# Second bias as one rounded product with stacked parts, the router's split in VectorE's wait for the roots, the prefix transposed ahead of up block 3

## The chip, the cores and the metric

The kernel runs on the 8 cores of one Trainium2 chip. Each core computes 512 of the 4 x 1024 tokens (128 channels), and all cores run the same program. The time is that of the device in microseconds, for the slowest core. Engines: PE is TensorE (PEld its weight loads), DVE VectorE, ACT ScalarE, POOL GpSimd, SP SyncE, which issues most loads.

## The reference, cut to what matters

```python
xn = layernorm(x)
out = x + rwkv_block(xn) + moe(xn)

def rwkv_block(x):                       # time mixing, then channel mixing
    h = ln(x, ln1); hx = shift(h)        # shift: the token before
    k, v = mix_k(h, hx) @ att_kw.T, mix_v(h, hx) @ att_vw.T
    sr = sigmoid(mix_r(h, hx) @ att_rw.T)
    x = x + (sr * wkv_scan(decay, first, k, v)) @ att_ow.T    # scan over time
    h = ln(x, ln2); hx = shift(h)
    kk = relu(mix_k2(h, hx) @ f_kw.T) ** 2
    return x + sigmoid(mix_r2(h, hx) @ f_rw.T) * (kk @ f_vw.T)

def moe(x):                              # 8 experts, top 2, hidden 512
    probs = softmax(x @ Wr.T); w = top2_normalised(probs)     # w: token x expert
    for e in range(8):
        y = gelu(x @ W1[e].T + b1[e]) @ W2[e].T + b2[e]
        out = out + y * w[:, e]
```

The scan runs over 1024 tokens of a sequence; a core owns one half of it. Every core also works through the first half's keys and values (the "prefix", x_pre) for the state with which its own half begins.

## The kernel before

**Tiles.** A core holds its 512 tokens as four tiles of 128 tokens x 128 channels (names with _tok), or turned, channels on partitions, as 128 x 512. TensorE turns a tile by a product with the identity. All experts run over all tokens, and w_tok, the weight of token and expert (zero for most), scales each expert's output.

**Experts.** `up(e)` makes the hidden layer of expert e in four blocks of 128 channels, each 128 x 512 in one of three PSUM banks. A block is three passes (`split_mm`): an operand in f32 is split into a rounded part (type f32r, `_hi`) and the rest (`_lo`), and hi x hi, lo x hi and hi x lo are summed. ScalarE rounds W1 (`round_w1(e)`), VectorE subtracts for the rest (`split_w1(e)`), ScalarE applies GELU with the first bias (`gelu(e)`). `down(e)` is 16 plain f32 products of 128 x 128 x 128 (each is two passes in the trace) into one of two banks. VectorE's `take_y(e)` adds them, times w_tok, to acc (four steps, y_taken).

**Second bias.** b2 is added for all experts at once: w_tok is turned (four transposes into 8 x 128 each), ScalarE copies it to wT, TensorE multiplies the four pieces of wT by b2_sb (8 x 128) into bank A[1], and VectorE adds that to acc (acc_ready).

**Router.** wr_parts holds the router's weights, rounded and rest, made by VectorE. Logits are eight small products. VectorE picks the best two; GpSimd raises e to their gap (`ed`); VectorE makes the shares and w_tok from it.

**Order.** Each engine has one queue, written out by hand, and semaphores hold them together. On TensorE: warm-up products, turning of the own tokens, blocks 0 to 2 of up(0), logits, turning of z_tok (own tokens, second normalisation) when norm_zm is there, block 3 of up(0), turning of zp_tok (prefix) when norm_zp is there, up(1), keys and values, down(0), blocks 0 to 2 of up(2), down(1), the other keys and values, block 3 of up(2), turning of w_tok, up(3), bias product, down(2), up(4), down(3), output projection (`attention_out`, waits for rw_ready), up(5), down(4), up(6), `turn_h2`, down(5), up(7), gate, channel mixing and down(6), down(7). On VectorE the routing, the scans and `take_y` alternate; rw is what the output projection needs, o_ps says that it is done, x1 is the sum behind it. On GpSimd: constants, decay, three powers (rp for the prefix's normalisation, ed, r2). All loads but small_sb are issued by SP in one queue; the program's order is that of their use.

A[0] to A[2] are the three banks for everything but experts.

Of the kernel before, what the change touches and what calls it, by code (L numbers as in the profile page):

```python
# [5 lines left out]
P = 128  # L6
BATCH, TIME, CH = 4, 1024, 128
# [21 lines left out]
G_BUFS = 3  # L29
PRE_N = TOK - 1  # L30
# [3 lines left out]
def build(nc, x_own, x_pre, small, kvr, mats, b2, w12, out):  # L34
# [3 lines left out]
    with ExitStack() as ctx:  # L38
# [9 lines left out]
        b2_sb = sb("b2_sb", [EXP, CH])  # L48
        fk_hi, fk_lo = sb("fk_hi", [P, HID], f32r), sb("fk_lo", [P, HID], f32r)
        w_sb = sb("w_sb", [P, EXP, 2, HID])  # L50
        w1_hi, w1_lo = sb("w1_hi", [P, EXP, HID], f32r), sb("w1_lo", [P, EXP, HID], f32r)
# [29 lines left out]
        share2, share, w_tok = (sb(n, [P, NT, EXP]) for n in ("share2", "share", "w_tok"))  # L81
        wT = sb("wT", [EXP, TOK])
# [32 lines left out]
        def vec(col):  # L115
# [29 lines left out]
        logit_ps, logit_sb, gap_ready, ed_ready, w_ready, wT_ps, wT_sb, b2_ps, acc_ready = (  # L145
            sem(n) for n in ("logit_ps", "logit_sb", "gap_ready", "ed_ready", "w_ready", "wT_ps", "wT_sb", "b2_ps",
# [26 lines left out]
        def _(sp):  # L173
# [8 lines left out]
            sp.dma_start(b2_sb[:], b2).then_inc(b2_in, 16)  # L182
            sp.dma_start(w_sb[:, 2, 1, :], w12[2, 1]).then_inc(w2_in[2], 16)
            for e in range(3, EXP):
                sp.dma_start(w_sb[:, e, 0, :], w12[e, 0]).then_inc(w1_in[e], 16)
                sp.dma_start(w_sb[:, e, 1, :], w12[e, 1]).then_inc(w2_in[e], 16)
                if e == 4:
                    sp.dma_start(mats_sb[:], mats).then_inc(mats_in, 16)
# [6 lines left out]
        def _(pe):  # L195
# [12 lines left out]
            def up(e, ms=range(HC)):  # L208
                pe.wait_ge(w1_split, e + 1)
                for m in ms:  # L210
# [4 lines left out]
                    split_mm(H[i % 3][:], w1_hi[:, e, cols], w1_lo[:, e, cols], x_hi[:], x_lo[:]).then_inc(up_done, 1)  # L215
# [57 lines left out]
            up(0, range(3, HC))  # L273
            pe.wait_ge(norm_zp, 1)
            turn(A[2], zp_tok, range(NT)).then_inc(zpT_ps, 1)
            up(1)
# [25 lines left out]
            for n in range(NT):  # L302
                last = nc.tensor.transpose(tile(A[0], n)[0:EXP, :], w_tok[:, n, :], ident[:])
            last.then_inc(wT_ps, 1)
            up(3)
            pe.wait_ge(rt_ready, 2)
            pe.wait_ge(wT_sb, 1)
            pe.wait_ge(b2_in, 16)
            for n in range(NT):
                last = mm(tile(A[1], n), wT[:, n * P:(n + 1) * P], b2_sb[:], start=True, stop=True)  # L310
            last.then_inc(b2_ps, 1)
# [62 lines left out]
        def _(act):  # L374
# [68 lines left out]
            A_(wT[:], A[0][0:EXP, :], ACT.Copy).then_inc(wT_sb, 1)  # L443
# [19 lines left out]
        def _(dve):  # L463
# [300 lines left out]
```

## Time and profile before

| | |
|---|---|
| median of 3 runs | 83.99 us (82.39 to 91.86) |
| the profiled execution | 82.43 us |
| its span, slowest core (core 5) | 80.6 us |
| spans of the other cores | 79.8 to 80.3 us |
| granted TensorE clock, mean of every core | 1.000 |
| PE busy | 75.1 us (93%) |
| DVE busy | 59.2 us (74%) |
| ACT busy | 44.4 us (55%) |
| POOL busy | 6.2 us (8%) |

The span runs from the first to the last instruction of a core. The profiled execution's own time is 1.8 us above it. The busy share is an average over stages that have different limits; what releases an engine at each place is in the timeline and in the chain of work that ended last.

### The profile page before, as it was taken

To read this page: it belongs to the slowest core of one execution; us is meant where nothing else is said; L and a number is where in the kernel's file an instruction comes from. 1 tells how busy PE (TensorE), PEld (TensorE's weight loads), DVE (VectorE), ACT (ScalarE), POOL (GpSimd) and SP (SyncE) were. 2 spreads that over 40 slices of the span, in tenths; PEclk is the share of its full clock that TensorE was granted. 3 is DMA by queue.
4 is the path that set the end of the run, shared out by engine and by line. 5 is a ranking of instruction groups with operands and counts; after the bars stand their busy time and mean duration, and the time that the engine had idled before them with its cause. 6 is when DMAs were issued, how large, how long until landed. Compare 5 with 4: busy or idle time off the path is not lost.

```text
span 80.6 us, 1326 instructions; the slowest of 8 cores (79.8 to 80.6 us)
## 1 busy us (share of the span) xinstructions
PE 75.1 (93%) x476; PEld 61.8 (77%) x476; DVE 59.2 (74%) x162; ACT 44.4 (55%) x73; POOL 6.2 (8%) x25
## 2 busy tenths in 40 slices
PE   2977989989999999999999999999999999999980
PEld 1313667555998976879989988998998889999970
DVE  3068979996999929999999999684199934660940
ACT  4219992999965987990079109607923981500000
POOL 6230050000000700000000001400000000000000
DMA  1979799999700000000000000000000000000022
GB/s 25 255 169 300 268 310 312 311 316 258 262 8 0 0 0 0 0 0 0 0 4 8 0 0 0 0 0 0 8 0 0 0 0 0 0 0 8 0 69 65
DMA packets 3623, 5.96 MB, mean 74 GB/s; under 512 B 536, under 2 KB 1184, under 8 KB 3616
## 3 DMA queue, kind: packets, MB, share of 16 engines
q1 hardware_dynamic: 3472, 5.84, 25.2%
q8 instruction: 4, 0.07, 0.3%
q10 hardware_dynamic: 144, 0.03, 0.3%
q14 instruction: 3, 0.02, 0.1%
HBM read 5.60 MB, written 0.26 MB: 73 GB/s over the span
## 4 chain that ended last, share of the span: by engine, by line
PE 80%; DVE 7%; DMA 5%; ACT 3%; issue 1%; ACTq 0%
PE ps_y L228 33%; PE ps_h L199 8%; PE ps_h L201 8%; PE ps_h L200 7%; DMA x_tok<-x_own 5%; PE ps_a L352 4%; PE ps_a L228 2%; PE ps_a L205 2%; DVE xn_tok L528 1%; PE ps_a L310 1%; PE ps_a L199 1%; PE ps_a L200 1%; PE ps_a L201 1%; PE ps_a L319 1%; PE ps_a L333 1%
## 5 line engine op out<-in xcount | busy, mean ns | idle before, releaser
L390 ACT ACTIVATE g<-ps_h,small_sb 128x512 f32<-128x512 f32 x32 | 21.1, 690 | 14.5 <-PE ps_h L201 14.3
L228 PEld LDWEIGHTS ps_y<-w_sb,g 128*128 128x128 f32 x240 | 28.0, 192 | 1.0 <-issue 0.5
L228 PE MATMUL ps_y<-w_sb,g 128*128 128x128 f32 x240 | 28.4, 275 | 0.0
L199 PE MATMUL ps_h<-x_hi,w_hi 128*128 128x512 f32 x29 | 12.4, 429 | 0.3 <-ACT g L390 0.3
L201 PE MATMUL ps_h<-x_hi,w_lo 128*128 128x512 f32 x29 | 11.4, 394 | 0.0
L200 PE MATMUL ps_h<-x_lo,w_hi 128*128 128x512 f32 x29 | 11.4, 394 | 0.0
L491 DVE TENSOR_TENSOR w_lo<-w_sb,w_hi 128x512 fp32r<-128x512 f32 x7 | 4.8, 683 | 5.2 <-ACT w_hi L380 5.2
L514 DVE SCALAR_TENSOR_TENSOR acc<-ps_y,w_tok,acc 128x128 f32<-128x128 f32 x24 | 6.7, 343 | 0.8 <-PE ps_y L228 0.8
L234 PE MATMUL ps_h<-warm 128*128 128x512 bf16 x13 | 5.1, 525 | 2.4 <-DVE warm L517 1.5
L199 PEld LDWEIGHTS ps_h<-x_hi,w_hi 128*128 128x128 f32 x29 | 5.5, 189 | 2.2 <-ACT g L390 1.2
L201 PEld LDWEIGHTS ps_h<-x_hi,w_lo 128*128 128x128 f32 x29 | 5.4, 188 | 1.3
L200 PEld LDWEIGHTS ps_h<-x_lo,w_hi 128*128 128x128 f32 x29 | 5.5, 190 | 0.8
L234 PEld LDWEIGHTS ps_h<-warm 128*128 128x128 bf16 x13 | 1.6, 127 | 5.2 <-issue 2.0
L683 DVE TENSOR_TENSOR kk<-kk 128x512 f32<-128x512 f32 x4 | 2.8, 693 | 3.1 <-ACT kk L460 3.1
L380 ACT ACTIVATE w_hi<-w_sb 128x512 fp32r<-128x512 f32 x7 | 4.4, 623 | 0.0
L477 DVE BATCH_NORM_STATS2 bn<-x_tok 128x6 f32<-128x128 f32 x9 | 1.9, 281 | 2.9 <-DMA x_tok<-x_own 2.9
L352 PE MATMUL ps_a<-mats_sb,kk 128*128 128x128 f32 x32 | 3.7, 275 | 0.0
L352 PEld LDWEIGHTS ps_a<-mats_sb,kk 128*128 128x128 f32 x32 | 3.7, 192 | 0.0
L460 ACT ACTIVATE kk<-ps_a 128x512 f32<-128x512 f32 x4 | 2.4, 598 | 2.2 <-PE ps_a L201 1.9
L723 POOL TENSOR_TENSOR r<-var,neg_half 128x5 f32<-128x5 f32 x1 | 1.2, 1166 | 22.3 <-DVE var L657 22.3
L721 POOL TENSOR_TENSOR ed<-euler,gap 128x4 f32<-128x4 f32 x1 | 1.4, 1447 | 14.4 <-DVE gap L599 14.4
L686 DVE SCALAR_TENSOR_TENSOR th<-th,ps_a 128x512 f32<-128x512 f32 x1 | 0.7, 686 | 2.4 <-PE ps_a L352 2.4
(174 smaller groups left out, 109.1 us busy)
## 6 DMA issues: line engine op xcount, KB each, us to landing
w_sb<-w SPq DMA_DIRECT2D x16, 256.0 KB, 7.7
mats_sb<-mats SPq DMA_DIRECT2D x1, 640.0 KB, 9.3
x_tok<-x_own SPq DMA_DIRECT2D x1, 256.0 KB, 3.7
xp_tok<-x_pre SPq DMA_DIRECT2D x1, 256.0 KB, 5.0
out<-out_sb SPq DMA_DIRECT2D x4, 64.0 KB, 1.7
kvr_sb<-kvr SPq DMA_DIRECT2D x1, 192.0 KB, 5.4
small_sb<-small ACTq DMA_DIRECT2D x1, 26.5 KB, 3.8
b_sb<-b SPq DMA_DIRECT2D x1, 4.0 KB
```

Of the source, the lines that this page charges most:

```text
L199: mm(dst, w_h, a_h, start=True, stop=False)
L200: mm(dst, w_h, a_l, start=False, stop=False)
L201: return mm(dst, w_l, a_h, start=False, stop=True)
L228: last = mm(dst, g[:, e % G_BUFS, m, n * P:(n + 1) * P], w_sb[:, e, 1, m * P:(m + 1) * P], start=(m == 0), stop=(m == HC - 1))
L234: mm(H[0][:], warm[:, 0:P], warm[:], start=True, stop=True)
L352: last = mm(tile(A[0], n), kk[:, j, n * P:(n + 1) * P], mats_sb[:, FV_W + j * P:FV_W + (j + 1) * P], start=(j == 0), stop=(j == HC - 1))
L380: A_(w1_hi[:, e], w_sb[:, e, 0, :], ACT.Copy).then_inc(w1_rounded, 1)
L390: A_(g[:, e % G_BUFS, m, :], H[i % 3][:], ACT.Gelu, bias=vec(B1 + i)).then_inc(gelu_done, 1)
L460: A_(kk[:, j, :], A[1 + j % 2][:], ACT.Relu).then_inc(relu_done, 1)
L491: V.tensor_tensor(w1_lo[:, e], w_sb[:, e, 0, :], w1_hi[:, e].bitcast(f32), ALU.subtract)\
L514: V.scalar_tensor_tensor(out=acc[:, n, :], in0=tile(Y[e % 2], n), scalar=w_tok[:, n, e:e + 1], in1=before[:, n, :], op0=ALU.mult, op1=ALU. ...
L683: V.tensor_tensor(kk[:, j, :], kk[:, j, :], kk[:, j, :], ALU.mult).then_inc(kk_ready, 1)
```

## The change

1. The bias product. The host lays b2 out as 96 x 512: for each tile n a block of 8 rows that has b2 in the columns of tile n and zeros elsewhere (32 rows in all), and this three times. w_tok is made three times side by side (w_thrice, 128 x 96), turned by one transpose, and copied as f32r to wT (96 x 128). The first two thirds of wT stay rounded; the third is replaced by what rounding left. b2_parts has the rounded b2 in its first and last third and the rest in its second. So one f32r product of 96 rows and 512 columns sums hi x hi, hi x lo and lo x hi. GpSimd makes b2_parts (a copy of 96 x 512, a subtraction of 32 x 512) and the third of wT (a subtraction of 32 x 128). The load of b2 grows from 4 to 192 KB and stands behind expert 3's.
2. VectorE. The two wr_parts steps move from behind the prefix statistics to the wait for roots_own, and the wait for small_in with them. split_w1(3) moves from ahead of the shares to behind take_y(0). The step that adds the bias to acc moves from behind split_w1(4) to behind take_y(2), and split_w1(5) moves ahead of take_y(2).
3. TensorE. Block 3 of up(0) moves behind the turning of zp_tok.
4. The parts of W1 have four buffers instead of eight.

```diff
@@ 
+W1_BUFS = 4
@@ -45,10 +46,10 @@
         kvr_sb, mats_sb = sb("kvr_sb", [P, 3, P]), sb("mats_sb", [P, LATER])
-        b2_sb = sb("b2_sb", [EXP, CH])
+        b2_sb, b2_parts = sb("b2_sb", [3 * NT * EXP, TOK]), sb("b2_parts", [3 * NT * EXP, TOK], f32r)
         fk_hi, fk_lo = sb("fk_hi", [P, HID], f32r), sb("fk_lo", [P, HID], f32r)
         w_sb = sb("w_sb", [P, EXP, 2, HID])
-        w1_hi, w1_lo = sb("w1_hi", [P, EXP, HID], f32r), sb("w1_lo", [P, EXP, HID], f32r)
+        w1_hi, w1_lo = sb("w1_hi", [P, W1_BUFS, HID], f32r), sb("w1_lo", [P, W1_BUFS, HID], f32r)
         wr_parts = sb("wr_parts", [P, 2 * EXP], f32r)
@@ -78,8 +79,11 @@
         m1, m2, f1, f2, gap, ed, dn, g1 = (sb(n, [P, NT]) for n in ("m1", "m2", "f1", "f2", "gap", "ed", "dn", "g1"))
-        share2, share, w_tok = (sb(n, [P, NT, EXP]) for n in ("share2", "share", "w_tok"))
-        wT = sb("wT", [EXP, TOK])
+        share2, share = sb("share2", [P, NT, EXP]), sb("share", [P, NT, EXP])
+        w_thrice = sb("w_thrice", [P, 3, NT, EXP])
+        w_tok = w_thrice[:, 0]
+        wT_full, wT = sb("wT_full", [3 * NT * EXP, P]), sb("wT", [3 * NT * EXP, P], f32r)
@@ -179,11 +184,12 @@
             sp.dma_start(w_sb[:, 1, 1, :], w12[1, 1]).then_inc(w2_in[1], 16)
-            sp.dma_start(b2_sb[:], b2).then_inc(b2_in, 16)
             sp.dma_start(w_sb[:, 2, 1, :], w12[2, 1]).then_inc(w2_in[2], 16)
...
                 sp.dma_start(w_sb[:, e, 1, :], w12[e, 1]).then_inc(w2_in[e], 16)
+                if e == 3:
+                    sp.dma_start(b2_sb[:], b2).then_inc(b2_in, 16)
                 if e == 4:
@@ up
+                b = e % W1_BUFS
-                    split_mm(H[i % 3][:], w1_hi[:, e, cols], w1_lo[:, e, cols], x_hi[:], x_lo[:]).then_inc(up_done, 1)
+                    split_mm(H[i % 3][:], w1_hi[:, b, cols], w1_lo[:, b, cols], x_hi[:], x_lo[:]).then_inc(up_done, 1)
@@ -270,9 +277,9 @@
             turn(A[1], z_tok, range(NT)).then_inc(zmT_ps, 1)
-            up(0, range(3, HC))
             pe.wait_ge(norm_zp, 1)
             turn(A[2], zp_tok, range(NT)).then_inc(zpT_ps, 1)
+            up(0, range(3, HC))
             up(1)
@@ -299,16 +306,16 @@
             pe.wait_ge(vx_ready, 2)
-            for n in range(NT):
-                last = nc.tensor.transpose(tile(A[0], n)[0:EXP, :], w_tok[:, n, :], ident[:])
-            last.then_inc(wT_ps, 1)
+            nc.tensor.transpose(A[0][0:3 * NT * EXP, 0:P], w_thrice[:].rearrange("p o n e -> p (o n e)"), ident[:])\
+              .then_inc(wT_ps, 1)
             up(3)
             pe.wait_ge(rt_ready, 2)
-            pe.wait_ge(wT_sb, 1)
-            pe.wait_ge(b2_in, 16)
-            for n in range(NT):
-                last = mm(tile(A[1], n), wT[:, n * P:(n + 1) * P], b2_sb[:], start=True, stop=True)
-            last.then_inc(b2_ps, 1)
+            pe.wait_ge(wT_sb, 2)
+            pe.wait_ge(wT_split, 1)
+            pe.wait_ge(b2_split, 1)
+            mm(A[1][:], wT[:], b2_parts[:], start=True, stop=True).then_inc(b2_ps, 1)
@@ round_w1
-                A_(w1_hi[:, e], w_sb[:, e, 0, :], ACT.Copy).then_inc(w1_rounded, 1)
+                A_(w1_hi[:, e % W1_BUFS], w_sb[:, e, 0, :], ACT.Copy).then_inc(w1_rounded, 1)
@@ -440,7 +448,8 @@
             act.wait_ge(wT_ps, 1)
-            A_(wT[:], A[0][0:EXP, :], ACT.Copy).then_inc(wT_sb, 1)
+            A_(wT[:], A[0][0:3 * NT * EXP, 0:P], ACT.Copy).then_inc(wT_sb, 1)
+            A_(wT_full[2 * NT * EXP:], A[0][2 * NT * EXP:3 * NT * EXP, 0:P], ACT.Copy).then_inc(wT_sb, 1)
             for e in range(3, EXP):
@@ -488,7 +497,8 @@
                 dve.wait_ge(w1_rounded, e)
-                V.tensor_tensor(w1_lo[:, e], w_sb[:, e, 0, :], w1_hi[:, e].bitcast(f32), ALU.subtract)\
+                b = e % W1_BUFS
+                V.tensor_tensor(w1_lo[:, b], w_sb[:, e, 0, :], w1_hi[:, b].bitcast(f32), ALU.subtract)\
                  .then_inc(w1_split, 1)
@@ -505,7 +515,7 @@
                 dve.wait_ge(down_done, NT * (e + 1))
-                if e == 2:
+                if e == 3:
                     dve.wait_ge(acc_ready, 1)
@@ -521,6 +531,11 @@
             neg = step(V.tensor_scalar(column(neg_mean[:]), mv[:, :, 0:1], -1.0, None, ALU.mult))
+            dve.wait_ge(small_in, 16)
+            V.tensor_copy(wr_parts[:, 0:EXP], small_sb[:, WR:WR + EXP]).then_inc(wr_rounded, 1)
+            dve.wait_ge(wr_rounded, 1)
+            V.tensor_tensor(wr_parts[:, EXP:], small_sb[:, WR:WR + EXP], wr_parts[:, 0:EXP].bitcast(f32), ALU.subtract)\
+             .then_inc(wr_split, 1)
             dve.wait_ge(roots_own, 1)
@@ -538,15 +553,10 @@
                  .then_inc(x_split, 1)
-            dve.wait_ge(small_in, 16)
             dve.wait_ge(x_pre_in, 16)
...
             V.tensor_scalar(varp[:, NT:], mvp[:, NT - 1, 1:2], EPS, None, ALU.add).then_inc(pre_stats, 1)
-            V.tensor_copy(wr_parts[:, 0:EXP], small_sb[:, WR:WR + EXP]).then_inc(wr_rounded, 1)
-            dve.wait_ge(wr_rounded, 1)
-            V.tensor_tensor(wr_parts[:, EXP:], small_sb[:, WR:WR + EXP], wr_parts[:, 0:EXP].bitcast(f32), ALU.subtract)\
-             .then_inc(wr_split, 1)
             split_w1(1)
@@ -606,15 +616,17 @@
                                    aa[:, 0:1]).then_inc(pre_sum, 1)
-            split_w1(3)
             dve.wait_ge(ed_ready, 1)
...
             after(step(V.tensor_tensor(share[:], share2[:], pick1[:], ALU.add)))
-            V.tensor_tensor(w_tok[:], share[:], bcast(g1), ALU.mult).then_inc(w_ready, 1)
+            V.tensor_tensor(w_thrice[:], share[:].rearrange("p (o n) e -> p o n e", o=1).to_broadcast([P, 3, NT, EXP]),
+                            g1[:].rearrange("p (o n u) -> p o n u", o=1, u=1).to_broadcast([P, 3, NT, EXP]),
+                            ALU.mult).then_inc(w_ready, 1)
             dve.wait_ge(w_ready, 1)
             take_y(0)
+            split_w1(3)
             dve.wait_ge(exp_b, 1)
@@ -623,9 +635,6 @@
             split_w1(4)
-            dve.wait_ge(b2_ps, 1)
-            dve.wait_ge(y_taken, NT * 2)
-            V.tensor_tensor(flat(acc[:]), flat(acc[:]), A[1][:], ALU.add).then_inc(acc_ready, 1)
             dve.wait_ge(exp_o, 1)
@@ -646,8 +655,11 @@
                                    op0=ALU.mult, op1=ALU.mult).then_inc(rw_ready, 1)
+            split_w1(5)
             take_y(2)
-            split_w1(5)
+            dve.wait_ge(y_taken, NT * 3)
+            dve.wait_ge(b2_ps, 1)
+            V.tensor_tensor(flat(acc[:]), flat(acc[:]), A[1][:], ALU.add).then_inc(acc_ready, 1)
             dve.wait_ge(o_ps, 1)
@@ -719,6 +731,16 @@
+            rest = slice(NT * EXP, 2 * NT * EXP)
+            pool.wait_ge(b2_in, 16)
+            G.tensor_copy(b2_parts[:], b2_sb[:]).then_inc(b2_rounded, 1)
+            pool.wait_ge(b2_rounded, 1)
+            G.tensor_tensor(b2_parts[rest], b2_sb[rest], b2_parts[rest].bitcast(f32), ALU.subtract).then_inc(b2_split, 1)
+            third = slice(2 * NT * EXP, 3 * NT * EXP)
+            pool.wait_ge(wT_sb, 2)
+            G.tensor_tensor(wT[third], wT_full[third], wT[third].bitcast(f32), ALU.subtract).then_inc(wT_split, 1)
             pool.wait_ge(stats2, 1)
@@ -747,7 +769,11 @@
     w12 = lay(np.stack([w1, w2], axis=1))
-    b2 = lay(a(L0_ffn_b2))
+    b2 = np.zeros((NT, EXP, NT, CH), np.float32)
+    for n in range(NT):
+        b2[n, :, n] = a(L0_ffn_b2)
+    b2 = lay(np.concatenate([b2.reshape(NT * EXP, NT * CH)] * 3))
```

## Rows read from the trace of the kernel before

**Rows 1.** The page: chain that ended last by engine, and transfer rate in 40 slices

```profile
GB/s 25 255 169 300 268 310 312 311 316 258 262 8 0 0 0 0 0 0 0 0 4 8 0 0 0 0 0 0 8 0 0 0 0 0 0 0 8 0 69 65
...
PE 80%; DVE 7%; DMA 5%; ACT 3%; issue 1%; ACTq 0%
```

**Rows 2.** Timeline of TensorE, prefix: start us, us, engine line op [idle before <-releaser]

```profile
16.47 0.50 PE L199 MATMUL ps_h<-x_hi,w_hi 128*128 128x512 f32 x1 [0.29 <-ACT g L390]
```

**Rows 3.** Timeline of TensorE's weight loads, same columns

```profile
13.12 0.42 PEld L205 LDWEIGHTS ps_a<-ident,zp_tok 128*128 128x128 f32 x4 [0.28 <-DVE zp_tok L553]
...
47.44 0.19 PEld L199 LDWEIGHTS ps_h<-x_hi,w_hi 128*128 128x128 f32 x1 [0.19 <-DVE w_lo L491]
```

**Rows 4.** Timeline of TensorE, 31 to 48 us

```profile
31.74 0.60 PE L303 MATMUL ps_a<-ident,w_tok 128*8 128x128 f32 x4
32.09 0.48 PE L199 MATMUL ps_h<-x_hi,w_hi 128*128 128x512 f32 x1
...
34.49 0.39 PE L200 MATMUL ps_h<-x_lo,w_hi 128*128 128x512 f32 x1
34.72 0.39 PE L201 MATMUL ps_h<-x_hi,w_lo 128*128 128x512 f32 x1
35.04 1.15 PE L310 MATMUL ps_a<-b_sb,wT 8*128 8x128 f32 x8
36.13 3.84 PE L228 MATMUL ps_y<-w_sb,g 128*128 128x128 f32 x32
...
46.16 0.39 PE L317 MATMUL ps_a<-mats_sb,rw 128*128 128x128 f32 x2
46.38 1.06 PE L319 MATMUL ps_a<-mats_sb,rw 128*128 128x128 f32 x8
```

**Rows 5.** Timeline of VectorE

```profile
6.19 0.20 DVE L525 RECIPROCAL r<-root 128x8 f32<-128x8 f32 x1 [0.41 <-ACT root L397]
...
10.57 0.16 DVE L546 CAST wr_parts<-small_sb 128x8 fp32r<-128x8 f32 x1
...
10.88 0.68 DVE L491 TENSOR_TENSOR w_lo<-w_sb,w_hi 128x512 fp32r<-128x512 f32 x1
...
26.15 0.74 DVE L495 SCALAR_TENSOR_TENSOR xv<-dif,small_sb,hm 128x512 f32<-128x512 f32 x1
...
28.21 0.08 DVE L607 DVE_READ_ACCUMULATOR2_ANT aa<- 128x1 f32 x1
29.84 0.69 DVE L491 TENSOR_TENSOR w_lo<-w_sb,w_hi 128x512 fp32r<-128x512 f32 x1 [1.55 <-ACT w_hi L380]
...
31.40 1.13 DVE L514 SCALAR_TENSOR_TENSOR acc<-ps_y,w_tok,x_tok 128x128 f32<-128x128 f32 x4
...
36.55 0.68 DVE L491 TENSOR_TENSOR w_lo<-w_sb,w_hi 128x512 fp32r<-128x512 f32 x1
37.15 0.68 DVE L628 TENSOR_TENSOR acc<-acc,ps_a 128x512 f32<-128x512 f32 x1
...
45.06 0.69 DVE L647 SCALAR_TENSOR_TENSOR rw<-num,den 128x513 f32<-128x513 f32 x1
...
46.70 0.68 DVE L491 TENSOR_TENSOR w_lo<-w_sb,w_hi 128x512 fp32r<-128x512 f32 x1
```

**Rows 6.** Timeline of ScalarE

```profile
14.50 0.68 ACT L390 ACTIVATE g<-ps_h,small_sb 128x512 f32<-128x512 f32 x1
...
32.52 0.57 ACT L443 ACTIVATE wT<-ps_a 8x512 f32<-8x512 f32 x1
...
35.74 0.62 ACT L380 ACTIVATE w_hi<-w_sb 128x512 fp32r<-128x512 f32 x1
```

**Rows 7.** Timeline of GpSimd

```profile
1.88 0.57 POOL L712 IOTA ages<- 128x511 f32 x1
...
10.74 1.18 POOL L719 TENSOR_TENSOR rp<-varp,neg_half 128x5 f32<-128x5 f32 x1 [5.25 <-DVE varp L545]
26.31 1.45 POOL L721 TENSOR_TENSOR ed<-euler,gap 128x4 f32<-128x4 f32 x1 [14.39 <-DVE gap L599]
```

More of the change, by code:

```diff
@@ L143, in build @@
         pre_sum, rw_ready, o_ps = sem("pre_sum"), sem("rw_ready"), sem("o_ps")
-        logit_ps, logit_sb, gap_ready, ed_ready, w_ready, wT_ps, wT_sb, b2_ps, acc_ready = (
-            sem(n) for n in ("logit_ps", "logit_sb", "gap_ready", "ed_ready", "w_ready", "wT_ps", "wT_sb", "b2_ps",
+        logit_ps, logit_sb, gap_ready, ed_ready, w_ready, wT_ps, wT_sb, wT_split, b2_rounded, b2_split, b2_ps, acc_ready = (
+            sem(n) for n in ("logit_ps", "logit_sb", "gap_ready", "ed_ready", "w_ready", "wT_ps", "wT_sb",
+                             "wT_split", "b2_rounded", "b2_split", "b2_ps",
                              "acc_ready"))
```

## The prediction

> **What bounds the kernel now.** First I read the page's chain of work: TensorE is 80% of it, the rest is the prefix (first load, statistics, a few VectorE steps) [rows 1]. So an edit is worth what it takes out of TensorE's own queue, plus any gap it closes there; time saved on VectorE counts only where TensorE waits for it. Second, TensorE's timeline and its weight loads, to see who releases it. In the prefix the fourth block of up(1) starts at 16.47 us, released by a GELU of ScalarE [rows 2], and the weight load for turning zp_tok at 13.12 us waits for VectorE's zp_tok [rows 3]. Behind 16.47 us TensorE runs nearly gapless; the one wait that this change touches is at 47.44 us, where up(5) waits 0.19 us for VectorE's w_lo [rows 3]. Third, VectorE and ScalarE around the parts that move [rows 5, 6], then GpSimd [rows 7].
>
> **The prefix.** The two wr_parts steps go into VectorE's wait of 0.41 us for the roots. They took 10.88 - 10.57 = 0.31 us where they stood [rows 5], so they fit with 0.1 us over. Their load, small_sb, must have landed by 5.7 us; if it were late, norm_x and the whole prefix would slip by as much (0 to 0.1 us). The 0.31 us that is freed at the old place lies behind the prefix statistics: GpSimd's power still runs 10.74 to 11.92 us [rows 7], and zp_tok is made behind it, so zp_tok comes no earlier. The logits and the turning of z_tok come up to 0.3 us earlier. Then TensorE stands idle until 13.12 us, for about 1 us, since up(0, 3), which filled that time, is now behind. From 13.12 us it has the four transposes (0.42 us, four of 0.105) and, ahead of the fourth block of up(1), four blocks of three passes at 0.23 us, with 0.08 us for the switch of type: 13.12 + 0.42 + 4 x 0.70 + 0.08 = 16.42 us. ScalarE lets that block start at 16.47 us [rows 2]. The GELU of block 3 began at 14.50 us behind hp [rows 6]; its block now ends near 14.48 us. Nothing won, nothing lost, and nothing to spare: 0, bounds -0.05 us (gain) and +0.1 us (loss). The transposes waited for zp_tok, not for the block ahead of them.
>
> **The turning of the weights.** Four transposes take 32.09 - 31.74 = 0.35 us [rows 4]; one is left. Gain 3/4 of that, 0.26 us; bounds 0.2 us (if the one keeps the cost of switching) and 0.33 us (3 x 0.11).
>
> **The bias product.** Passes of up follow one another in 34.72 - 34.49 = 0.23 us, so without the product the next one could start at 34.95 us; down(2) starts at 36.13 us. Eight f32 passes and their two switches cost 1.18 us [rows 4]. Now there is one f32r product of 512 columns: one pass of 0.23 us, 0.09 us to switch in (35.04 - 34.95, the gap ahead of the 8-row loads) and, as no row has 96 rows beside 128, the same again to switch out: 0.42 us. Gain 0.76 us. Bounds: 0.95 us if switches are free; 0.2 us if it were f32 passes, for which the nearest row is the eight of the output projection, 8 x 0.112 = 0.90 us [rows 4]. I take the value near the f32r rows, as its operands have their type.
>
> It has new waits: wT_sb twice, wT_split, b2_split, and all of TensorE's queue stands behind them. ScalarE's old copy took 0.57 us at 32.52 us for 512 columns [rows 6]; the two new ones of 128 columns are 0.2 to 0.3 us each, about the same sum, and end by 33.1 us. GpSimd's steps have no like in the trace. From below, IOTA writes 511 columns in 0.57 us; from above, a power of 5 columns takes 1.18 us [rows 7], and at that price per column a wide step would last tens of microseconds. I take the IOTA row, as a copy has no power to evaluate, and double it where two operands are read: copy 0.6, subtraction 1.2, last subtraction (128 columns) 0.4 us. The first two run from 27.8 to 29.8 us, behind ed [rows 7]; the last from 33.1 to 33.5 us. TensorE comes for the product at 34.95 - 0.26 = 34.69 us. They are hidden with 1.2 us of cover; beyond it each microsecond costs one. The b2 load of 192 KB goes ahead of experts 4 to 7 on SP's queue; at some 310 GB/s they land 0.6 us later. The loads end in the twelfth slice, before 24.2 us [rows 1], and expert 4's first part is used at 35.74 us [rows 6], so this is hidden by 10 us.
>
> **VectorE's order.** Before, the work from split_w1(3) at 29.84 us to the end of take_y(1) at 36.55 us took 6.71 us. VectorE had been free since 28.29 us, and sat 1.55 us waiting for w_hi [rows 5]. Now the routing steps stand first (ed is ready at 27.76 us), the split later. The threefold w_thrice adds 0.07 us (512 columns 0.69 us, 8 columns 0.16: 1 ns each) [rows 5], so take_y(1) ends at 28.29 + 6.71 + 0.07 = 35.07 us. split_w1(3) comes behind take_y(0): it starts 0.95 us of routing steps (31.40 - 29.84 - 0.61), 0.07 and 1.04 us (take_y(0)) after 28.29 us, ends at 31.0 us, and up(3) wants it at 32.09 - 0.26 = 31.83 us: cover 0.8 us.
>
> Then comes **a new wait**: split_w1(4) needs ScalarE's w_hi, which ended at 35.74 + 0.62 us [rows 6] and hangs on up(3), so it ends at 36.10 us. Of the 1.55 us VectorE keeps 0.45. Behind it the acc step (0.60 us) is gone: before, 36.55 to the end of rw was 45.06 + 0.69 - 36.55 = 9.20 us [rows 5], now 8.60: rw_ready at 44.70 us instead of 45.75. TensorE wants it for the output projection at 46.16 - 0.26 - 0.76 = 45.14 us [rows 4], its weight load 0.1 us sooner: cover 0.3 to 0.4 us. If that is gone, the product's gain is eaten one for one.
>
> split_w1(5) now stands ahead of take_y(2): it ends at 45.3 us, and up(5) wants it at 45.14 + (47.28 - 46.16) = 46.26 us. The wait at 47.44 us goes: the eight passes from 46.38 us end at 47.28 us, gain 0.16 us [rows 3, 4], bounds 0.1 and 0.2. take_y(2) and the acc step now stand ahead of x1, which can start at 46.9 us, before at 47.38 [rows 5]; the work behind it on VectorE comes no later. The four slots of w1 add no wait: slot e % 4 is rewritten only behind GELUs that waited for the blocks of e - 1. All later stages hang on TensorE and shift with it.
>
> **Sum.** 0 + 0.26 + 0.76 + 0.16 = 1.18 us. The profiled execution took 82.43 us for a span of 80.6; so 81.2 us and a span of 79.4. The median of the three runs, 83.99 us, lies 1.6 us above this execution, and their lowest, 82.39 us, equals it; the forecast is against 82.4. About 2%, 1.65 us, is what a measurement of this kernel can tell from no change.
>
> **Rivals.**
> A. GpSimd and VectorE hold each other up. The power for ed on 4 columns took 1.45 us, that on 5 columns 1.18 us; the longer began at 26.31 us, in the middle of a VectorE step with two SBUF inputs that ran from 26.15 to 26.89 us [rows 5, 7]. Against it: the power at 10.74 us also had a VectorE subtraction beside it, from 10.88 us, and both kept their usual time. With it, the two b2 steps hold VectorE's routing steps until 29.8 us, 1.1 us late; split_w1(3) is 0.3 us late for up(3), and the last subtraction gets in only behind the two scans, at about 35.2 us, ends at 35.6, and the product, due at 35.0 by then, waits 0.6 to 0.7 us. Loss 1.0 of the 1.18 us: 82.2 us.
> The Trainium skill, SBUF — State Buffer, section Who interferes with whom, says that GpSimd shares its pair of SBUF ports with VectorE under a lock held for a whole instruction. By that rule A is what happens, at A's time; the row with 1.45 us agrees with it, the one at 10.74 us doesn't decide.
> The Trainium skill's GPSIMD Engine Reference, section Performance versus the Vector engine, has 4497 ns for an addition of 2048 columns, so by an estimate from it 1.1 us for 512; by it the sum stays as it is.
> B. The product isn't one quick pass, because of its 96 rows or its type: gain 0.2 instead of 0.76, in all 0.62 us: 81.8 us. For it: no row has f32r on other than 128 rows. Against it: every f32r product of up is one pass.
> C. More is won: free switches (0.95), three full transposes (0.33), 0.2 at up(5), and 0.1 to 0.2 us in the prefix: 80.8 us or a little less. Against it: the releaser of the zp turning isn't touched.
> D. **Slower.** GpSimd is shut out as long as VectorE works. VectorE has no idle time from 27.6 us to its new wait at 35.07 us; if the b2 steps begin only there, 0.6 + 1.2 + 0.4 us and the signals between end at 37.5 us, so the product starts 2.8 us late, and if VectorE's next run, from 36.10 us, shuts them out again, 4 us or more. Net +1.7 to over +3 us: 84.1 to 86, say 84.6 us. It decides from the point where the last subtraction ends behind 34.69 + 1.18 = 35.9 us. For it: A's row. Against it: a GpSimd power got through beside VectorE steps every time.
>
> **How the numbers follow.** Forecast 0.56 at 81.2 us (own range 80.9 to 81.6), A 0.15, B 0.09, C 0.13, D 0.07. The range takes in the forecast, A, B and most of C: 80.5 to 82.5 us. Faster by over 2% is below 80.8 us: most of C and an edge of the forecast, 0.16. Slower by over 2% is above 84.0 us: nearly all of D, 0.06. Within 2%: 0.78.
>
> **What would show it.** Right: the zp turning still near 13.1 us and the fourth block of up(1) near 16.5; one transpose; one f32r product behind up(3), and down(2) at 35.1 us; about 1 us of idle time on VectorE ahead of split_w1(4), released by w_hi; up(5) at 46.3 us without a wait. Wrong: GpSimd as releaser of the product (A or D), routing steps far over 0.2 us (A), a wait of the output projection for rw, or the product over 0.5 us (B). The least sure are GpSimd's wide steps, which no row prices.

## The result and the profile after

The changed kernel took **91.99 us** (median of 7 executions, 91.36 to 92.35), the kernel before 83.99 us in the first three and 82.2 to 91.86 us over seven: ratio 1.1178, 95% interval 1.1126 to 1.1231. It is slower by 12%, and 9.5 us above the range's upper end. All seven executions of the changed kernel had at least six cores at a lower TensorE clock, so this ratio sets such executions against undisturbed ones of the kernel before.

The profiled execution took 91.36 us. First the span and the mean granted TensorE clock of each core:

```profile
core 0: 79.1 us, clock 1.000
core 1: 80.6 us, clock 0.979
core 2: 88.5 us, clock 0.858
core 3: 88.3 us, clock 0.857
core 4: 88.3 us, clock 0.859
core 5: 89.4 us, clock 0.839
core 6: 87.9 us, clock 0.860
core 7: 88.8 us, clock 0.859
```

One program, eight equal shares of work, and three kinds of core. Core 0, at full clock, took 79.1 us; I had forecast a span of 79.4. Core 1 lost 1.5 us, six cores lost 9 to 10 us. Of the slowest, core 5, the page has the clock in 40 slices (2.2 us each), the transfer rate and the chain:

```profile
PEclk9999985899888888888888888888888888888888
...
GB/s 26 262 159 318 306 316 321 314 330 251 0 0 0 0 0 0 0 0 0 4 7 0 0 0 0 0 0 0 7 0 0 0 0 0 0 0 0 7 59 59
...
PE 83%; DVE 8%; DMA 3%; POOL 2%; ACT 1%; issue 0%; ACTq 0%
```

The chain is TensorE's, as in [rows 1], but its clock falls twice. Stretches of core 5 separate the two. Columns: us, its length, busy time of TensorE, its weight loads, VectorE, ScalarE and GpSimd (each with the number of instructions), granted clock, DMA share, GB/s.

```profile
12.50:13.00 0.50, 0.37 (x3) 0.37 (x4) 0.43 (x4) 0.00 (x0) 0.00 (x0) 0.85 0.81 295
13.00:16.00 3.00, 3.00 (x10) 2.43 (x9) 2.56 (x9) 1.89 (x3) 0.00 (x0) 0.50 1.03 319
...
17.00:21.50 4.50, 4.50 (x19) 2.82 (x18) 3.03 (x6) 3.89 (x9) 0.00 (x0) 1.00 0.97 321
21.50:22.00 0.50, 0.50 (x7) 0.50 (x7) 0.50 (x2) 0.50 (x1) 0.00 (x0) 0.97 0.57 209
22.00:30.00 8.00, 8.00 (x54) 7.60 (x53) 7.76 (x21) 6.46 (x9) 2.73 (x3) 0.81 0.00 1
```

**Half clock**: 0.50 (1.2 GHz) for some 3.4 us from 12.9 us on (core 1: from 13.5 us): the passes of up stand 0.43 us apart there, at full clock 0.23. Core 1 shows no other loss. **Reduced clock**: 0.81 from 21.9 us to the end, 0.81 x 2.4 = 1.95 GHz, a value between the two levels: (89.4 - 21.9) x 0.19 = 12.8 us at most, of which the stages that don't hang on TensorE give some back. Cores 2 and 3 fell to 0.81 between 21.0 and 21.5 us without ever having been at 0.50, so the two are separate events.

Now core 0, which shows the change without them. TensorE's timeline:

```profile
12.91 0.66 PE L211 MATMUL ps_a<-ident,zp_tok 128*128 128x128 f32 x4 [1.43 <-DVE zp_tok L563]
13.32 0.48 PE L205 MATMUL ps_h<-x_hi,w_hi 128*128 128x512 f32 x1
...
16.29 0.50 PE L205 MATMUL ps_h<-x_hi,w_hi 128*128 128x512 f32 x1
...
31.55 0.27 PE L309 MATMUL ps_a<-ident,w_thrice 128*96 128x128 f32 x1
31.88 0.50 PE L205 MATMUL ps_h<-x_hi,w_hi 128*128 128x512 f32 x1
...
34.79 0.40 PE L318 MATMUL ps_a<-b_parts,wT 96*128 96x512 f32 x1
35.02 3.74 PE L235 MATMUL ps_y<-w_sb,g 128*128 128x128 f32 x32
...
45.22 1.06 PE L326 MATMUL ps_a<-mats_sb,rw 128*128 128x128 f32 x8
46.03 0.48 PE L205 MATMUL ps_h<-x_hi,w_hi 128*128 128x512 f32 x1
```

The product takes 35.02 - 34.79 = 0.23 us, one pass of up, with no switch on either side (1.18 us before, [rows 4]). The lone transpose costs 31.88 - 31.55 = 0.33 us, against 0.35 for four. up(5) at 46.03 us waits for nothing; its wait of 0.19 us [rows 3] is gone. But the zp turning now stands behind 1.43 us of idle time. VectorE's, GpSimd's and ScalarE's timelines of core 0:

```profile
9.98 0.68 DVE L501 TENSOR_TENSOR w_lo<-w_sb,w_hi 128x512 fp32r<-128x512 f32 x1
11.74 1.12 DVE L563 TENSOR_SCALAR zp_tok<-xp_tok,mvp,rp 128x128 f32<-128x128 f32 x4 [1.07 <-POOL rp L731]
...
28.33 1.22 DVE L622 TENSOR_TENSOR share<-pick,ed 128x32 f32<-128x32 f32 x1
...
36.23 0.69 DVE L501 TENSOR_TENSOR w_lo<-w_sb,w_hi 128x512 fp32r<-128x512 f32 x1 [0.21 <-ACT w_hi L388]
```

```profile
10.15 1.56 POOL L731 TENSOR_TENSOR rp<-varp,neg_half 128x5 f32<-128x5 f32 x1 [5.25 <-DVE varp L559]
...
27.54 0.60 POOL L737 CAST b_parts<-b_sb 96x512 fp32r<-96x512 f32 x1
28.22 1.28 POOL L739 TENSOR_TENSOR b_parts<-b_sb,b_parts 32x512 fp32r<-32x512 f32 x1
32.97 0.96 POOL L743 TENSOR_TENSOR wT<-wT_full,wT 32x128 fp32r<-32x128 f32 x1 [3.47 <-ACT wT_full L452]
```

```profile
32.34 0.26 ACT L451 ACTIVATE wT<-ps_a 96x128 fp32r<-96x128 f32 x1
32.62 0.27 ACT L452 ACTIVATE wT_full<-ps_a 32x128 f32<-32x128 f32 x1
```

GpSimd's copy and wide subtraction took 0.60 and 1.28 us, forecast 0.6 and 1.2; the last one took 0.96 instead of 0.4 us and ends at 33.93 us, 0.86 us before the product. The power took 1.56 us, not the 1.18 of [rows 7]. For the same power on core 0 of the kernel before:

```profile
10.12 1.18 POOL L719 TENSOR_TENSOR rp<-varp,neg_half 128x5 f32<-128x5 f32 x1 [5.27 <-DVE varp L545]
```
```profile
10.26 0.68 DVE L491 TENSOR_TENSOR w_lo<-w_sb,w_hi 128x512 fp32r<-128x512 f32 x1
```
```profile
15.86 0.50 PE L199 MATMUL ps_h<-x_hi,w_hi 128*128 128x512 f32 x1 [0.29 <-ACT g L390]
```

Before, the power began 0.14 us **ahead** of VectorE's split_w1(1); now, with the wr_parts steps gone from between, it begins 0.17 us **behind** it. From the power's start to the fourth block of up(1): before 15.86 - 10.12 = 5.74 us, now 16.29 - 10.15 = 6.14 us.

### The profile page after: what moved, and what is told of

It reads as the page before. It is cut to its first block, busy times and chain, and to the rows that moved or that the text cites. A ratio compares the mean times of both kernels' runs of the same rounds, so it can differ in the third digit from the quotient of the medians.

```text
span 89.4 us, 1310 instructions; the slowest of 8 cores (79.1 to 89.4 us)
## 1 busy us (share of the span) xinstructions
PE 84.1 (94%) x466; PEld 71.8 (80%) x466; DVE 60.7 (68%) x162; ACT 44.7 (50%) x74; POOL 8.9 (10%) x28
## 2 busy tenths in 40 slices
DMA packets 3718, 6.14 MB, mean 69 GB/s; under 512 B 544, under 2 KB 1184, under 8 KB 3712
## 4 chain that ended last, share of the span: by engine, by line
PE 83%; DVE 8%; DMA 3%; POOL 2%; ACT 1%; issue 0%; ACTq 0%
PE ps_y L235 36%; PE ps_h L205 9%; PE ps_h L206 9%; PE ps_h L207 9%; PE ps_a L359 5%; DMA x_tok<-x_own 3%; PE ps_a L235 2%; PE ps_a L211 2%; POOL rp L731 2%; DVE zp_tok L563 1%; DVE xn_tok L543 1%; PE ps_a L340 1%; PE ps_a L326 1%; PE ps_a L205 1%; PE ps_a L300 1%; PE ps_a L206 1%
## 5 line engine op out<-in xcount | busy, mean ns | idle before, releaser
L235 PEld LDWEIGHTS ps_y<-w_sb,g 128*128 128x128 f32 x240 | 33.1, 221 | 1.0 <-issue 0.5
L235 PE MATMUL ps_y<-w_sb,g 128*128 128x128 f32 x240 | 33.3, 306 | 0.0
L205 PE MATMUL ps_h<-x_hi,w_hi 128*128 128x512 f32 x29 | 13.8, 477 | 0.0
L206 PE MATMUL ps_h<-x_lo,w_hi 128*128 128x512 f32 x29 | 12.9, 443 | 0.0
L207 PE MATMUL ps_h<-x_hi,w_lo 128*128 128x512 f32 x29 | 12.8, 442 | 0.0
L524 DVE SCALAR_TENSOR_TENSOR acc<-ps_y,w_thrice,acc 128x128 f32<-128x128 f32 x24 | 6.7, 344 | 1.9 <-PE ps_y L235 1.9
L207 PEld LDWEIGHTS ps_h<-x_hi,w_lo 128*128 128x128 f32 x29 | 6.5, 223 | 1.4
L205 PEld LDWEIGHTS ps_h<-x_hi,w_hi 128*128 128x128 f32 x29 | 6.7, 230 | 1.2
L206 PEld LDWEIGHTS ps_h<-x_lo,w_hi 128*128 128x128 f32 x29 | 6.6, 228 | 1.0
L359 PE MATMUL ps_a<-mats_sb,kk 128*128 128x128 f32 x32 | 4.4, 308 | 0.0
```

The lines of the kernel that those rows point to most:

```text
L205: mm(dst, w_h, a_h, start=True, stop=False)
L206: mm(dst, w_h, a_l, start=False, stop=False)
L207: return mm(dst, w_l, a_h, start=False, stop=True)
L235: last = mm(dst, g[:, e % G_BUFS, m, n * P:(n + 1) * P], w_sb[:, e, 1, m * P:(m + 1) * P], start=(m == 0), stop=(m == HC - 1))
L359: last = mm(tile(A[0], n), kk[:, j, n * P:(n + 1) * P], mats_sb[:, FV_W + j * P:FV_W + (j + 1) * P], start=(j == 0), stop=(j == HC - 1))
L524: V.scalar_tensor_tensor(out=acc[:, n, :], in0=tile(Y[e % 2], n), scalar=w_tok[:, n, e:e + 1], in1=before[:, n, :], op0=ALU.mult, op1=ALU. ...
```

## The experiments

Three parts of the prefix could be at fault for the clock or the delay: the place of up block 3, the place of the wr_parts steps, the load of b2; or the middle part. Each kernel's spans and clocks were read per core. I use four numbers: the span of the cores at full clock (median); the ratio to the kernel before on the same chip, of undisturbed executions; in how many executions a pair of cores or more had the reduced clock (mean mostly 0.84 to 0.86 over the span; such an execution "fell"); and how many of the other cores had the half clock (mean 0.979).

| kernel | chip | full-clock span | ratio (95%) | reduced, executions | half, cores |
|---|---|---|---|---|---|
| before | 9, 4, 2 | 80.1 | | 1 of 79 | 11 of 628 |
| changed (four times) | 9, 4, 4, 2 | 79.3 | 1.0007 (0.996 to 1.005) in e5, 1.0012 (0.996 to 1.007) in e11 | 29 of 41 | 105 of 250 |
| middle alone | 4, 2 | 78.9 | 0.9857 (0.981 to 0.990), 0.9825 (0.976 to 0.989) | 1 of 18 | 7 of 140 |
| changed, block first | 4 | 79.3 | 0.9881 (0.982 to 0.994) | 0 of 6 | 1 of 48 |
| changed, wr steps late | 4 | 79.0 | 0.9944 (0.990 to 0.999) | 4 of 12 | 30 of 86 |
| prefix alone | 4, 2 | 80.4, 80.6 | 1.0185 (1.014 to 1.023) | 0 of 6, 6 of 8 | 35 of 94 |
| prefix alone and b2 load | 4 | 80.7 | | 2 of 6 | 18 of 44 |
| changed, filled | 9 | 79.3 | 0.9898 (0.985 to 0.994) | 3 of 12 | 2 of 90 |
| wr steps late, filled | 4 | 78.9 | 0.986 (0.980 to 0.992) | 2 of 6 | 1 of 44 |
| changed, paused | 2 | 80.0 | 1.0049 (1.001 to 1.009) | 0 of 13 | 40 of 104 |

The table leaves out chip 0, told next, and the first comparison, in which the changed kernel fell in 7 of 7 executions (on all eight cores in five) and the kernel before took 91.1 to 91.9 us in 3 of 7. All ratios of the table lie within 2% of 1; where the interval leaves 1 out, a small difference is shown.

**First four, on chip 0.** Each undoes or does one part.

```
 e1, block first: the changed kernel with
+            up(0, range(3, HC))
             pe.wait_ge(norm_zp, 1)
             turn(A[2], zp_tok, range(NT)).then_inc(zpT_ps, 1)
-            up(0, range(3, HC))
 e2, block behind: the kernel before with the opposite edit
 e3, wr late: the changed kernel, wr_parts steps again behind pre_stats
 e4, old prefix: e1 and e3 together
```

> The changed kernel with block 3 of up(0) back ahead of the turning of zp_tok; all else changed. Theory 1: TensorE's longer idle time ahead of 13 us and the gapless run behind it bring on the granted clock of 0.81 from about 21 us on every core. Then this kernel has the clock at 1.00 in about as many executions as the kernel before (4 of 7), and these take 81.0 to 81.5 us. Theory 2: what brings the low clock is elsewhere (bias product, GpSimd's steps, the larger load); then it keeps 0.84 to 0.86 on nearly all cores in all executions, 91.5 to 92.3 us. Theory 3: it is chance in all kernels alike; then about half the executions of each are at 0.84 to 0.86.

> The kernel before with one edit: block 3 of up(0) behind the turning of zp_tok. Theory 1: low clock (0.84 to 0.86) in nearly all executions, near 92 us or above. Theory 2: like the kernel before, about 82.4 us where the clock is 1.00, and that in about half of the executions. Theory 3: the same as theory 2.

> The changed kernel with the two wr_parts steps back behind the prefix statistics, block 3 still behind the turning. GpSimd's power then starts ahead of VectorE's two-input subtraction and takes 1.18 us again instead of 1.56; zp_tok is ready 0.38 us sooner, and TensorE's idle time shrinks from about 1.5 to 0.9 us. Theory 1 in the form that the idle time alone matters: clock at 1.00 in some executions, 80.9 to 81.4 us there. Theory 1 in the form that the gapless run behind matters: low clock as in the changed kernel, near 92 us. Theory 2: near 92 us.

> The changed kernel with both prefix parts undone; the bias product, the order on VectorE, the larger b2 load and the four buffers stay. Theory 1: clock at 1.00 in about half the executions, and there 81.2 us (the sum of the prediction without its prefix part, 1.18 us less than 82.4). Theory 2: low clock in all, 91.5 to 92.3 us.

Measured, against 84.31 us for the kernel before: e1 83.46 us, e2 85.65 (ratio 1.018, 1.009 to 1.027), e3 83.63 (0.985, 0.975 to 0.996), e4 83.45 (0.982, 0.974 to 0.990). The power took 1.56 us in e1 and 1.18 in e3 and e4: the order of the wr_parts steps decides it. Every kernel on this chip, the one before too, ran at mean clocks near 0.965 (cores 0 to 3) and 0.982 (cores 4 to 7). The profiles of e1 to e4 show why, here e1's slowest core:

```profile
PEclk9999999999988888889999999999999999999999
```

It is the same 0.81: it comes on all eight cores of all four kernels between 20 and 22.5 us and ends between 28 and 30 us on cores 4 to 7 and between 35 and 38 us on cores 0 to 3, instead of staying. e1 and e4 have it although their block 3 is ahead. So on this chip the reduced clock comes whatever the block's place, and the four can't tell what brings it; what shows is that the block behind costs 1.3 us by itself (e2), and that the middle part wins.

**Is it the kernel, or the first chip?** e5 is the changed kernel again on chip 9. e6 fills TensorE's idle time ahead of the zp turning:

```
+            for _ in range(5):
+                mm(A[2][:], warm[:, 0:P], warm[:], start=True, stop=True)
             pe.wait_ge(norm_zp, 1)
```

> The changed kernel itself, unaltered, next to the kernel before on the chip and in the hour of these experiments. Theory 1 (the change brings on the low clock by its prefix): ratio to before well above 1, 0.84 to 0.86 on most cores, 91 to 92 us. Theory 3 (how low the clock goes belongs to the chip, and the first comparison set the changed kernel's throttled executions against unthrottled ones of before): clock like that of the kernel before, and 0.98 to 0.99 of its time, near 83.4 us where before takes 84.3, with 0.2 us more than the version with the old prefix, since GpSimd's power takes 1.56 instead of 1.18 us.

> The changed kernel with five warm-up products (bf16, 512 columns) into bank A[2] in TensorE's idle time ahead of norm_zp. It does more work of no use. Theory 1 with the idle time as the cause: clock higher than in the changed kernel beside it, and 1 us or more faster; single cores at half clock from 13 to 16.5 us vanish. Theory 1 with the gapless run as the cause, and theory 3: the same time as the changed kernel within 0.3 us.

e5: 8 of 13 executions with the reduced clock, median 90.77 us, and 82.66 us without them, where the ratio is 1.0007. The kernel before fell in 1 of 23 beside it: it is the kernel. And 38 of 86 cores had the half clock; in e6, 2 of 90. The timeline of e6 on core 0 has the idle time cut from 1.43 to 0.36 us:

```profile
11.33 1.24 PE L281 MATMUL ps_a<-warm 128*128 128x512 bf16 x5
...
12.93 0.66 PE L211 MATMUL ps_a<-ident,zp_tok 128*128 128x128 f32 x4 [0.36 <-DVE zp_tok L565]
```

That separates the two events: work ahead of the zp turning removes the half clock, and the ratio of undisturbed executions falls from 1.0007 to 0.9898, but 3 of 12 executions still had the reduced clock.

**Which part brings the reduced clock?** On chip 4, e7 is the kernel before with both prefix moves, e8 the changed kernel with the old prefix (as e4), e9 the changed kernel, e10 e3 with two filling products.

> The kernel before with both prefix parts and nothing else: the wr_parts steps in the wait for roots, block 3 behind the turning of zp_tok. Theory 4 (TensorE's idle time of about 1.5 us ahead of 13 us): single cores at half clock for some 3.4 us in most executions, which show as a mean clock of 0.979 and 1.2 to 1.5 us more span on these cores, and the 0.81 clock on a pair of cores or more in about as many executions as in the changed kernel (8 of 13 on the last chip); unthrottled cores 80.0 to 80.4 us, GpSimd's power at 1.56 us. Theory 5 (the 0.81 clock comes from the middle part, or from all that is faster): half clock as above, but the 0.81 clock as seldom as in the kernel before (1 of 23).

> The changed kernel with the prefix of before (as e4), for a chip on which the kernel before runs at clock 1.00. Theory 4: as good as no half clock and seldom 0.81; median 81.2 us, ratio 0.986. Theory 5: 0.81 in half of the executions.

> The changed kernel unaltered, as the control for the three beside it. Both theories: half clock on single cores in nearly all executions, 0.81 in about half; 82.4 to 83.0 us without the latter, about 91 us with it.

> The changed kernel with the wr_parts steps at their old place (GpSimd's power 1.18 us, idle time about 0.55 us) and two warm-up products in what is left of TensorE's idle time. Theory 4: like e8 within 0.2 us, 81.2 us, no half clock, seldom 0.81. Theory 5: 0.81 as often as in the changed kernel, 81.2 us without it.

e8 never fell in 12 executions and took 81.71 us, e9 fell in 5 of 6 (91.14 us), e10 in 2 of 6 (81.08 to 81.96 us without). But e7 didn't fall either, in 6, though it has the whole prefix of e9; it had the half clock on 20 of 48 cores and took 84.01 us. So on this chip neither half of the change fell alone. What e7 lacks besides the middle part is the larger b2 load and the four slots of w1. Then, on the same chip, e11 is the changed kernel, e12 is e7 with that load and the four slots, e13 is e1, e14 is e3.

> The changed kernel unaltered, the control that says whether this chip shows the 0.81 clock at all. On the chips of e5 and e9 it did so in 8 of 13 and 5 of 6 executions; expected: in over half, near 91 us, else 82.2 to 83.0 us.

> The kernel before with both prefix parts, the b2 load of 192 KB behind expert 3 and the four buffers of W1; the bias product is the old one, of the first 8 rows. It has everything of the change that runs before 27 us. Theory 6 (only what runs before the clock falls, at about 22 us, can bring it on): the 0.81 clock as often as in the control. Theory 7 (it takes the unthrottled pace of the middle part, or is decided later): seldom, as in e7 (0 of 6), near 84 us.

> The changed kernel with block 3 back ahead of the turning of zp_tok (as e1), where the control shows 0.81. TensorE then has its gaps behind 15 us again, and its idle time is 0.7 us. If the gapless run from 13 us is needed for the 0.81 clock: none or few, 81.9 us (0.2 us above the middle part alone for GpSimd's longer power, and single cores at half clock now and then). If GpSimd's and VectorE's new positions suffice: as often as the control.

> The changed kernel with only the wr_parts steps at their old place (as e3), block 3 behind the turning, nothing in the gap of 0.55 us. If the gapless run is what is needed: the 0.81 clock in a third of executions or more, as in e10 (2 of 6). If the long idle time of 1.4 us is needed: none. Half clock on single cores less often than in the control. Without either 81.1 us.

e11 fell in 8 of 14 (90.45 us; ratio without them 1.0012, 0.996 to 1.007), e12 in 2 of 6 (84.05 us), e13 in none of 6 (81.59 us), e14 in 4 of 12 (82.16 us). e13 differs from e11 in the place of one block, and it lost both events; by chance alone, none of 6 beside 8 of 14 would come about once in 40 times. e14 prices the other move: its full-clock span is 79.0 against 79.3 us, and the power is back at 1.18 us, ahead of the subtraction:

```profile
10.22 1.18 POOL L731 TENSOR_TENSOR rp<-varp,neg_half 128x5 f32<-128x5 f32 x1 [5.25 <-DVE varp L555]
```
```profile
10.36 0.68 DVE L501 TENSOR_TENSOR w_lo<-w_sb,w_hi 128x512 fp32r<-128x512 f32 x1
```

e14 also says what the half clock goes by. Its idle time ahead of the zp turning is 0.55 us, and 35% of its cores had the half clock (30 of 86), hardly fewer than in the changed kernel (105 of 250) with 1.43 us; e13 idles 0.74 us there and had it on 1 of 48. So the length of the idle time isn't what decides by itself. What e13, e6 and e10 have and e14 lacks is passes of up or warm-up products between the turning of z_tok and that of zp_tok.

**How does the block's place do it?** Not by more work: both orders have the same. The difference is one wait. In the profiles of the kernel before, e8 and e13 every core waits 0.27 to 0.29 us for a GELU at the fourth block of up(1) [rows 2]; in those of the changed kernel, e7 and e14 no core waits between the zp turning and 22 us. Core 0 of e13:

```profile
16.33 0.50 PE L205 MATMUL ps_h<-x_hi,w_hi 128*128 128x512 f32 x1 [0.28 <-ACT g L398]
```

It shows in the busy time of the stretch from 13 to 22 us on core 0, for the kernel before, the changed one, e8, e13:

```profile
13.00:22.00 9.00, 8.66 (x45) 6.00 (x44) 8.08 (x18) 8.47 (x15) 0.00 (x0) 1.00 0.92 302
```
```profile
13.00:22.00 9.00, 9.00 (x46) 6.62 (x47) 8.00 (x19) 8.18 (x14) 0.00 (x0) 1.00 0.96 325
```
```profile
13.00:22.00 9.00, 8.67 (x42) 5.82 (x41) 7.83 (x21) 7.80 (x14) 0.00 (x0) 1.00 1.00 306
```
```profile
13.00:22.00 9.00, 8.65 (x43) 6.00 (x44) 8.00 (x20) 8.12 (x14) 0.00 (x0) 1.00 0.94 313
```

With the block ahead, TensorE has that pause of about 0.3 us. With the block behind, the block's passes have used it up (in e14 too, whose turning isn't late), and TensorE works without one from the zp turning on. The theory: the reduced clock comes where this pause is missing. The rival: it comes from the move itself (what runs when on eight cores) or from the load. e15 puts a pause back into the changed kernel, by making the third block of up(1) wait for one GELU more; e16 is the changed kernel, e17 is e7 and e18 is e8 once more, all on chip 2.

```
-                        pe.wait_ge(gelu_done, i - 2)
+                        pe.wait_ge(gelu_done, i - 1 if i == 6 else i - 2)
```

> The changed kernel with one wait made stricter: the third block of up(1) waits for the GELU one block later (of block 5 of all, 5 in place of 4), so TensorE stands still for some 0.7 us around 15.5 to 16.2 us, though block 3 stays behind the turning. If the gapless run from 13 to 22 us is what brings on the 0.81 clock: in few executions or none, and unthrottled cores 79.9 us (0.6 us longer than the changed kernel's 79.3), half clock on single cores as often as in the control (4 of 10 cores). If it is the long idle time ahead of 13 us, or the sharp start behind it: 0.81 as often as the control.

> The changed kernel unaltered, the control for this chip: 0.81 clock in over half of the executions (21 of 33 so far where the kernel before has it in 1 of 62), about 91 us; else 82.2 to 83.0 us.

> The kernel before with both prefix parts (as e7), again, since 0 of 6 there stands against 2 of 6 with the larger load beside it. If the load and the four buffers are needed for the 0.81 clock: 0 again, 84.0 us. If e7 was luck: some.

> The changed kernel with the prefix of before (as e8), the fastest version so far, again beside the other three: 0.81 in none, ratio 0.98 to 0.99, 80.7 to 82.1 us.

e16 fell in 8 of 8 (90.99 us), e15 in 0 of 13 (83.0 us, with all its half-clock cores, 40 of 104). Only cores at full clock have the pause, five of the eight in e15's profile. Core 0 of e15 and its stretch, of which the rest of the 0.85 us without work is a zp turning that comes later than 13 us:

```profile
16.60 0.50 PE L205 MATMUL ps_h<-x_hi,w_hi 128*128 128x512 f32 x1 [0.63 <-ACT g L398]
```
```profile
13.00:22.00 9.00, 8.15 (x37) 5.71 (x38) 7.39 (x20) 7.30 (x13) 0.00 (x0) 1.00 0.98 322
```

Against it e16, core 0, where the clock goes:

```profile
13.00:22.00 9.00, 8.63 (x42) 6.26 (x43) 7.98 (x22) 7.72 (x14) 0.00 (x0) 1.00 0.96 315
22.00:22.25 0.25, 0.25 (x5) 0.25 (x4) 0.25 (x1) 0.25 (x1) 0.00 (x0) 1.00 0.32 123
22.25:22.50 0.25, 0.25 (x5) 0.25 (x4) 0.25 (x1) 0.25 (x1) 0.00 (x0) 0.89 0.07 25
22.50:30.00 7.50, 7.50 (x50) 7.10 (x49) 7.25 (x19) 5.95 (x9) 3.27 (x3) 0.81 0.00 0
```

This core fell with 8.63 us of work in the stretch, no more than the kernels that hardly ever fall: its zp turning starts at 13.37 us, and behind it there is no wait. So it is the wait that goes with the fall, if anything does, and not the busy time of the stretch. Over chips 9, 4 and 2 the kernels with the wait fell in 2 of 116 executions, those without it in 46 of 91.

e17 fell in 6 of 8 (92.25 us), without the middle part and without the larger load: the prefix is enough, on this chip, and the idea behind e12 (that the larger load is needed) falls. e18 took 81.55 us; one of its 6 executions reached 91.41 us, with an earlier fall and means of 0.825 and 0.846.

## Why the prediction was wrong

**The step that failed** is the prefix, priced at 0 with bounds of -0.05 and +0.1 us: "Nothing won, nothing lost, and nothing to spare". It lost three times.
1. *"GpSimd's power still runs 10.74 to 11.92 us"*, and so zp_tok and its turning stay. I had freed 0.31 us in front of split_w1(1) and not asked what then starts ahead of the power. It is the subtraction, and the power takes 1.56 us: 0.4 us to the fourth block of up(1) on core 0; 0.3 us of full-clock span (e14 against e11). This is rival A's mechanism, at a place where I hadn't put it. I had read this row as evidence against A ("a VectorE subtraction beside it"), when it showed only a subtraction that came second.
2. *"Then TensorE stands idle until 13.12 us, for about 1 us."* It was 1.43 us. I priced it as idle time that nobody waits for and didn't ask what a prefix with no passes of up in it does to TensorE's clock: half clock on 42% of the cores outside the reduced ones (105 of 250), about 1.2 us on each (median span 80.5 against 79.3 us). As the slowest of eight counts and no execution of it had all eight cores at full clock, every one pays: the changed kernel without reduced cores is at ratio 1.0007, with the idle time filled at 0.9898.
3. The wait of [rows 2], 0.29 us for a GELU, I let the move use up at no price. In the kernel without it the clock fell to 0.81 on two to six cores in 29 of 41 executions, and on six or eight in all 7 of the result, and 9 us were lost. No term, no rival and no chance of the prediction spoke of the clock at all; it was 1.000 on all eight cores of the profile before, and I took that for given, though one of the three runs before had taken 91.86 us. That the lost wait is the cause is supported by e13 and e15, but not shown on every chip (see Open).

**The rest** holds to within a tenth of a microsecond at full clock, by luck in part: two errors cancel. The middle part was forecast at 1.18 us; the full-clock span went from 80.1 to 78.9 us, 1.2 us. In it the transposes gave about 0.02 us instead of 0.26 (one costs what four cost; the lower bound of 0.2 was no bound), the product 0.95 instead of 0.76, its upper bound, since no switch cost showed; the wait of up(5) 0.19 instead of 0.16.
The routing steps were held, as A said: the step on share (32 columns) took 1.22 us until GpSimd's subtraction ended. But A's price of 1.0 us was wrong: w_tok's path had slack on TensorE, and the last subtraction, in conflict too (0.96 us, against 0.46 beside VectorE's take_y on core 0 of e1, e3 and e4), ended before the product was due. The Trainium skill, SBUF — State Buffer, section Who interferes with whom, has a lock between GpSimd and VectorE held for a whole instruction; by it these three rows are one thing, and in them the trace agrees. It doesn't agree where GpSimd began first: before, the power of 1.18 us from 10.12 us and the subtraction of 0.68 us from 10.26 us overlapped, and neither took longer.
VectorE's new wait for w_hi was 0.21 us instead of 1, and cost nothing. B and D did not occur: the product is one pass, and GpSimd was never shut out. C had the product right and the transposes wrong.

**What each part is worth**, by the table: the middle part -1.2 us, the wr_parts steps +0.3, the block's place 0 at full clock (79.3 in e13 and in the changed kernel), +1.1 us by the half clock (ratio 1.0012 in e11, 0.9881 in e13), and another 8 to 9 us where the reduced one comes. The best version is therefore the changed kernel with the old prefix (e8, e18): 81.6 us, 1.4 to 1.8% under the kernel before, 80.65 us at best. It isn't free of the reduced clock either: it fell in 1 of 18 executions, and has it on chip 0.

**Open.** The pause doesn't hold off the reduced clock everywhere: on chip 0 it came in e1 and e4, which have the pause, and in the first comparison the kernel before, which has it too, took over 91 us in 3 of 7 executions. And e15's pause also makes all that follows 0.6 us later, so it isn't shown that the pause acts as a pause rather than by shifting what overlaps the last loads; e13, with a pause of 0.28 us and no shift, speaks for the pause. Why prefix alone fell in 6 of 8 on one chip and 0 of 6 on another, why wr late and the filled kernels, gapless too in that stretch (e10), fell less often (9 of 30), and why the kernel before was so slow in 3 of 7 executions at first and in 1 of 79 later, no run settles.

## What to carry to other kernels

On an engine that bounds the kernel with eight cores at work, a short wait is not only a loss and an idle stretch not only free: before a move closes the one or opens the other, look at the granted clock of that stretch on every core, and give the clock a rival with a price. When a step is taken out in front of another, ask which instruction on the neighbouring engine now starts second; a trace in which two overlap unharmed says only that this order is unharmed. Count waits, not only busy time: a fixed stretch also counts what merely begins late. And test such a move on more than one chip, with many executions, as one profile may show none of it.

## What the runs showed of the hardware

- The reduced clock of 0.81 came between 21.0 and 23.0 us on neighbouring pairs of cores (2-3, 4-5, 6-7 in the profile above, 0-1 alone in e17) and stayed to the end; on chip 0 it came on all eight and ended after 7 to 8 us (cores 4 to 7) or some 15 us (cores 0 to 3). The Trainium skill, TensorE: Matmul & The Clock Gate, Part 1, has a peak-current limiter that takes a whole die to 13/16, 1.95 GHz. The trace agrees on the value; it differs on the die: cores 0 and 1 kept their clock beside 2 and 3.
- In e17's profile, a fall near 22.5 us, of the slowest core:

```profile
PEclk9999999999888888888888888888888888888888
```

- A half clock on single cores, for some 3.4 us and about 1.2 us of time, when TensorE had had only narrow logits products, transposes and idle time since some 10 us (0.55 us ahead of the zp turning in e14, 1.43 in the changed kernel); five warm-up products in the gap bring it from 38 of 86 cores to 2 of 90.
- A lone f32 transpose of 96 columns between f32r passes holds TensorE for 0.33 us, four for 0.35; an f32r product of 96 rows between passes of 128 rows costs 0.23 us and no switch.
